# Two attention layers on one core: waits and order at both ends, and the output of every second late batch normalised by DVE alone

## What was changed

- Step LATE and every second batch behind it (21, 23, 25, 27, 29, 31) go through DVE's turn_and_normalise, so o_turn, o_back and ACT's two copies fall away for batches 21, 23, 25 and 27. DVE's way uses the weights in another row order (W_O1T), and the bias of V comes in ahead, in bias_o1.
- The product of V's bias and the output weights, which TensorE added twice at the end (with_bias), is made once at the start (project_bv) and added to the residual by POOL.
- Start: v_aug's third buffer is cleared by POOL in place of DVE, bv_wide is made by ACT in place of DVE, W_O1 is loaded with the first weights, and biased_x(0) moves from step 1 to step 2 (the other calls likewise two steps later).
- End: values(30) no longer waits for o_n of batch 29 and stands behind attn_out(14) and turn(31, 1); the pieces after step 31 are reordered; the output of group 14 is made by ACT in place of DVE and stored ahead of group 15.
- The bank of the last turn changes one step earlier (late(n + 1)), with its waits.

```diff
@@ names of batches
-        TURNED = [*range(NB), LAST - 2, LAST]
+        LATE = NB + 5
+        TURNED = [*range(NB), *range(LATE, N, 2)]
-            return D_ps[1] if r == 3 and late(n) else E_ps
+            return D_ps[1] if r == 3 and late(n + 1) else E_ps
@@ sync
-            for G in range(NG - 5, NG - 2):
+            for G in range(NG - 5, LAST_G):
                 store(G)
             for b in range(2):
                 sp.wait_ge(s_y_last, b + 1)
...
-            store(NG - 2)
@@ tensor: values, turn
-                if by_dve(n - 1):
+                if by_dve(n - 1) and n < LAST - 1:
                     pe.wait_ge(s_on, n)
...
+                if r == 3 and n == LATE - 1:
+                    pe.wait_ge(s_y, NORM_IN_D0 - NG0)
...
-                elif r == 1 and n == LATE:
-                    pe.wait_ge(s_y, NORM_IN_D0 - NG0)
...
-                    pe.wait_ge(s_exp, UN * n + (2 if late(n) else 3))
+                    pe.wait_ge(s_exp, UN * n + (2 if late(n + 1) else 3))
@@ tensor: attn_out, bias
+                    if G < NG - 2 and by_dve(2 * G + 1):
+                        pe.wait_ge(s_aTt, turned_by_dve(2 * G + 1))
...
+                    w_o1 = W(W_O1T if by_dve(2 * G + b) else W_O1)
...
-            def with_bias(out, g, b):
-
-                pe.wait_ge(s_bv, 2)
+            def residual(out, g, b):
                 mm(out, ident[:], x3b_all[:, g, half(b)], start=True, stop=False)
-                mm(out, bv_wide[:, 1], W(W_O1), start=False, stop=False)
...
-                pe.wait_ge(s_bv, 1)
-                mm(O_ps[:, half(2)], bv_wide[:, 0], W(W_O), start=True, stop=True).then_inc(s_bo, 1)
+                pe.wait_ge(s_bv, 2)
+                for k, w_o in enumerate((W_O, W_O1)):
+                    last = mm(O_ps[:, half(2 + k)], bv_wide[:, k], W(w_o), start=True, stop=True)
+                last.then_inc(s_bo, 1)
@@ tensor: late_step
-                if n > LATE:
+                if n > LATE and by_pe(n - 3):
                     o_back(n - 3)
                 turn(n - 1, 2)
-                if n > LATE:
-                    turn(n - 1, 3)
+                turn(n - 1, 3)
                 if n == LAST:
                     turn_xn2(m - 4)
                 values(n - 2)
-                if n == LATE:
-                    turn(n - 1, 3)
                 if n == LAST:
                     turn(n, 0)
+                    attn_out(NG - 2)
+                    turn(n, 1)
                     values(n - 1)
-                    turn(n, 1)
                     return
...
-                o_turn(n - 2)
+                if by_pe(n - 2):
+                    o_turn(n - 2)
@@ tensor: behind step 31
             turn(LAST, 2)
+            of_29 = sum_at(NG - 2)[:, half(1)]
+            residual(of_29, LAST_G - 1 - NG0, 1)
+            turn(LAST, 3)
             o_turn(LAST - 1)
-            attn_out(NG - 2)
-            of_29 = sum_at(NG - 2)[:, half(1)]
-            with_bias(of_29, LAST_G - 1 - NG0, 1)
-            turn(LAST, 3)
             attn_out_turned(LAST - 2, of_29, s_OP)
             values(LAST, (0,))
             o_back(LAST - 1)
             values(LAST, (1,))
             attn_out_30()
             pe.wait_ge(s_exp, UN * N)
-            with_bias(last_sum(1), LAST_G - NG0, 1)
+            residual(last_sum(1), LAST_G - NG0, 1)
@@ scalar
             def start():
+                for k, n in enumerate((BV, BV1)):
+                    A(bv_wide[:, k], ident[:], ACT.Identity, bias=col(n), scale=0.0).then_inc(s_bv, 1)
                 xn_out(0)
...
                     exps(n, 0)
+                    exps(n, 1)
                     o_out(n - 1)
-                    exps(n, 1)
                     return
...
             norm_b(NG - 2)
+            xn2_out(NG - 2)
             y_last(0)
             y_last(1)
@@ vector
+                V.tensor_copy(bias_o1[:, 0], rep[:, R_BO1])
+                V.tensor_tensor(bias_o1[:, 1], O_ps[:, half(3)], rep[:, R_BO1], ALU.add)
                 V.tensor_tensor(bias_og[:], O_ps[:, half(2)], rep[:, R_BO], ALU.add).then_inc(s_bsum, 1)
...
-                V.memset(v_aug[:, RV - 1], 0.0).then_inc(s_ones2, 1)
-                dve.wait_ge(s_ones2, 1)
-                V.memset(v_aug[:, RV - 1, :, :, :, HD], 1.0).then_inc(s_ones2, 1)
-                dve.wait_ge(s_ident, 2)
-                for k, n in enumerate((BV, BV1)):
-                    V.tensor_scalar(bv_wide[:, k], ident[:], 0.0, col(n), ALU.mult, ALU.add).then_inc(s_bv, 1)
                 k_first_out(0, D_ps[1][:, half(0)])
...
-                normalise(n - 2)
+                if by_dve(n - 2):
+                    turn_and_normalise(n - 2)
+                else:
+                    normalise(n - 2)
...
             norm_last(0)
             norm_last(1)
-            y_whole()
@@ gpsimd
-                for ring in range(RV - 1):
+                for ring in range(RV):
                     G_.memset(v_aug[:, ring], 0.0).then_inc(s_ones, 1)
...
-                if first_layer(m) and m > 0:
-                    biased_x(m)
+                if first_layer(m - 1):
+                    biased_x(m - 1)
...
-                if n == 1:
-                    pool.wait_ge(s_bsum, 2)
-                    biased_x(0)
```

More of the change, by code:

```diff
@@ L32 @@
 R_BO, R_BG, R_B2, R_BO1, NREP = 0, 1, 2, 3, 4
-W_K, W_Q, W_V, W_G, W_O, W_1, W_2, W_Q1, W_K1, W_V1, W_O1, W_O1T, NW = 0, 1, 2, 3, 4, 5, 9, 13, 14, 15, 16, 17, 18
+W_K, W_Q, W_V, W_G, W_O, W_O1, W_1, W_2, W_Q1, W_K1, W_V1, W_O1T, NW = 0, 1, 2, 3, 4, 5, 6, 10, 14, 15, 16, 17, 18
 def build(nc, x, ctxT, mask, w, vecs, rows, out):
@@ L47, in build @@
         s_vecs, s_rows, s_vec_ready = sem("vectors_loaded"), sem("rows_loaded"), sem("vectors_scaled")
-        s_ident, s_zero, s_ones, s_ones2 = sem("ident_made"), sem("kbd_zeroed"), sem("v_aug_set"), sem("v_aug_2_set")
+        s_ident, s_zero, s_ones = sem("ident_made"), sem("kbd_zeroed"), sem("v_aug_set")
         s_S, s_max, s_sub = sem("scores_ready"), sem("max_ready"), sem("max_subtracted")
@@ L83, in build @@
         bias_og = sb("bias_og", [128, 128])
+        bias_o1 = sb("bias_o1", [128, 2, 128])
         expo = sb("expo", [128, 2])
@@ L145, in build @@
         turned_by_pe = lambda n: n + 1 - turned_by_dve(n)
-        LATE = NB + 5
         late = lambda n: n >= LATE
@@ L203, in _ @@
             load_w(W_V, 1, s_w_v)
-            load_w(W_G, 2, s_w_go)
+            load_w(W_G, 3, s_w_go)
             load_mask(1)
@@ L466, in attn_out @@
                         mm(bank[:, half(b)], ident[:], x3b_all[:, G - NG0, half(b)], start=True, stop=False)
-                        last = mm(bank[:, half(b)], aT[:, G % 2, b], W(W_O1), start=False, stop=True)
+                        last = mm(bank[:, half(b)], aT[:, G % 2, b], w_o1, start=False, stop=True)
                     else:
-                        last = mm(bank[:, half(b)], aT[:, G % 2, b], W(W_O1), start=True, stop=True)
+                        last = mm(bank[:, half(b)], aT[:, G % 2, b], w_o1, start=True, stop=True)
                 if G < NG - 2:
                     last.then_inc(s_OP, 1)
-            def with_bias(out, g, b):
-                pe.wait_ge(s_bv, 2)
+            def residual(out, g, b):
                 mm(out, ident[:], x3b_all[:, g, half(b)], start=True, stop=False)
-                mm(out, bv_wide[:, 1], W(W_O1), start=False, stop=False)
             def attn_out_turned(n, out, done):
@@ L719, in v_out @@
                 if any_group(G):
-                    if G < RV - 1:
+                    if G < RV:
                         act.wait_ge(s_ones, 2 * G + 2)
-                    elif G == RV - 1:
-                        act.wait_ge(s_ones2, 2)
                     else:
@@ L788, in late_step @@
                     exps(n, 0)
+                    exps(n, 1)
                     o_out(n - 1)
-                    exps(n, 1)
                     return
-                o_out(n - 2)
+                if by_pe(n - 2):
+                    o_out(n - 2)
                 if odd:
@@ L951, in norm_last @@
                                 ).then_inc(s_xn_last, 1)
[L953 to L958, removed]
             def sum_x3(g):
@@ L1133, in biased_x @@
                 pool.wait_ge(s_xn, g + 1)
+                if g == 0:
+                    pool.wait_ge(s_bsum, 2)
                 xs = x_all[:, 2 * g:2 * g + 2]
@@ L1144, in biased_x3 @@
                 pool.wait_ge(s_x3, g + 1)
-                G_.tensor_tensor(grouped(x3b_all[:, g]), grouped(x3[:, g % 2]), per_row(rep[:, R_BO1]), ALU.add).then_inc(s_x3b, 1)
+                G_.tensor_tensor(grouped(x3b_all[:, g]), grouped(x3[:, g % 2]), bias_o1[:] if by_dve(NB + 2 * g + 1) else per_row(rep[:, R_BO1]), ALU.add
+                                 ).then_inc(s_x3b, 1)
             def norm_12():
@@ L1239, in _laid_out @@
     turned = lambda a: a.reshape(2, 4, 2, 8, -1).transpose(1, 0, 2, 3, 4).reshape(128, -1)
```

(4 more changed lines are left out.)

## The computation

```
tgt1 = layer_norm(x, g1, be1)
x1   = x + attn(tgt1, tgt1, mask) @ Wo.T + bo + (ctx @ Wg.T + bg)
x2   = x1 + relu(layer_norm(x1, g2, be2) @ W1.T + b1) @ W2.T + b2

Q = x2 @ Wq.T + bq ;  K, V = ctx @ Wk.T + bk, ctx @ Wv.T + bv     # layer 1, no mask
out = layer_norm(softmax(Q K^T / sqrt(8)) V @ W_o.T + b_o + x2) * ln_gamma + ln_beta
```

## Where the time went without the edit

| | |
|---|---|
| median of 3 runs | 231.41 us (231.2 to 231.5) |
| profiled execution | 231.37 us, span 229.5 us |
| PE busy over the span | 215.3 us (94%) |
| PE busy from 80 to 130, from 180 to 210 and from 210 to 222 us | 50.00 of 50, 30.00 of 30, 10.32 of 12 us |
| DVE busy over the span; from 180 to 210 us | 176.4 us (77%); 25.66 of 30 us |
| POOL busy over the span | 178.1 us (78%) |
| chain that ended last, by engine | PE 79%, POOL 7%, DVE 5% |

### One profiled run, no edit

One profiled execution on the slowest core, in us unless ns is written; L12 is line 12 of the kernel. 1 busy time (PEld: TensorE's weight loads), 2 busy tenths in 40 slices (PEclk: granted clock), 3 DMA queues, 4 the chain that ended last, 5 costly groups with the idle time before them and its releaser, 6 DMA issues.

```text
span 229.5 us, 7365 instructions
## 1 busy us (share of the span) xinstructions
PE 215.3 (94%) x2370; PEld 165.4 (72%) x2370; DVE 176.4 (77%) x1301; ACT 143.7 (63%) x314; POOL 178.1 (78%) x229
## 2 busy tenths in 40 slices
PE   6797988999999999999999999999999999999781
PEld 6575666777798777977779777786677777777560
DVE  3897888978788786985859855676678887888672
ACT  2565558576685767755666557766666586866441
POOL 3689989897979979797795966777877878789911
PEclk9999999999999999999999999999999999999997
DMA  6207172000000000000000000000000101000002
GB/s 190 75 19 220 40 220 106 16 1 26 0 3 24 3 23 4 4 23 1 26 0 3 24 3 16 11 3 27 3 24 9 40 16 34 20 31 3 23 5 90
DMA packets 7814, 8.09 MB, mean 35 GB/s; under 512 B 1632, under 2 KB 7136, under 8 KB 7776
## 3 DMA queue, kind: packets, MB, share of 16 engines
q1 hardware_dynamic: 7488, 7.35, 10.0%
q10 hardware_dynamic: 288, 0.27, 0.4%
HBM read 4.60 MB, written 1.05 MB: 25 GB/s over the span
## 4 chain that ended last, share of the span: by engine, by line
PE 79%; POOL 7%; DVE 5%; issue 2%; DMA 2%; SPq 1%; ACT 1%; POOLq 0%; ACTq 0%
PE E L301 15%; PE S L256 13%; PE O L280 11%; PE D L430 6%; POOL t_sb L1105 5%; PE D L301 4%; PE S L301 4%; PE D L413 3%; PE D L422 3%; PE D L373 3%; PE D L374 2%; PE D L400 2%; PE O L464 1%; PE O L463 1%; DVE t_sb L836 1%
## 5 line engine op out<-in xcount | busy, mean ns | idle before, releaser
L1105 POOL TENSOR_TENSOR t_sb<-t_sb,mx 128x512 f32<-128x512 f32 x128 | 130.3, 1040 | 29.6 <-DVE t_sb L836 16.9
L636 ACT ACTIVATE p_sb<-E 128x512 f32<-128x512 f32 x85 | 50.7, 597 | 47.9 <-PE E L301 46.9
L836 DVE TENSOR_SCALAR_CACHE_REDUCE t_sb<-S 128x128 f32<-128x128 f32 x256 | 55.8, 286 | 17.5 <-PE S L256 17.5
L834 DVE CUSTOM_DVE_ANT_0 t_sb<-S,mb 128x128 f32<-128x128 f32 x256 | 56.4, 284 | 8.7 <-PE S L256 8.6
L301 PE MATMUL E<-ident,t_sb 128*128 128x128 f32 x340 | 53.0, 278 | 3.0 <-ACT p_sb L636 3.0
L301 PEld LDWEIGHTS E<-ident,t_sb 128*128 128x128 f32 x340 | 37.6, 141 | 23.7 <-POOL t_sb L1105 16.5
L256 PE MATMUL S<-kbd,q_sb 32*128 32x512 f32 x256 | 36.5, 639 | 0.6 <-ACT kbd L694 0.5
L280 PE MATMUL O<-p_sb,v_aug 128*32 128x128 f32 x960 | 32.4, 276 | 0.0
L280 PEld LDWEIGHTS O<-p_sb,v_aug 128*32 128x32 f32 x960 | 24.4, 109 | 6.1 <-issue 5.8
L834 DVE DVE_READ_ACCUMULATOR2_ANT mx<- 128x1 f32 x256 | 21.3, 83 | 0.0
L836 DVE DVE_READ_ACCUMULATOR t_sb<-S 128x1 f32 x256 | 21.3, 83 | 0.0
(11 more groups left out here) (160 smaller groups left out, 354.0 us busy)
## 6 DMA issues: line engine op xcount, KB each, us to landing
kbd<-k_sb SPq DMA_DIRECT2D x60, 32.0 KB, 1.8
x_all<-in_x SPq DMA_DIRECT2D x8, 128.0 KB, 2.8
m_all<-in_mask SPq DMA_DIRECT2D x8, 128.0 KB, 3.2
cT<-in_ctxT SPq DMA_DIRECT2D x2, 512.0 KB, 5.4
out_dram<-y_out SPq DMA_DIRECT2D x7, 128.0 KB, 1.9
wT<-in_w SPq DMA_DIRECT2D x1, 512.0 KB, 6.2
wT<-in_w SPq DMA_DIRECT2D x1, 320.0 KB, 5.7
rep<-in_rows ACTq DMA_DIRECT2D x1, 256.0 KB, 4.0
```

The source lines that it names most:

```text
L636: A(p_sb[:, u % RP], turn_bank(n, r)[:], ACT.Exp).then_inc(s_exp, 1)
L834: last = V.tensor_tensor_reduce(t, s, mb[:, n % 2], 1.0, -3.4e38, ALU.add, ALU.max, top)
L836: last = V.tensor_scalar(t, s, 1.0, None, ALU.mult, ALU.max, accum_out=top)
L1105: G_.tensor_tensor(t, t, mx[:, u % RT].unsqueeze(2).to_broadcast([128, UH, S]), ALU.subtract).then_inc(s_sub, 1)
```

## A guess before measuring

The prediction took TensorE to bound the late steps, with the chain through ACT, DVE and POOL at the start and DVE at the end. Gains of 0.9 + 1.4 + 2.0 = 4.3 us gave 227.1 us, range 225.5 to 229.3.

## Timing with the edit

The edit saved 1.4% of the run time.

The changed kernel took 227.86 us (median of 4 runs, 227.29 to 228.69) against 231.31 us for the kernel before in the same comparison: 0.986 of it, with a 95% interval of 0.982 to 0.990, or 3.45 us less.

What follows compares the result with a forecast made beforehand.

Steps and rivals of the forecast that it cites:

- The end: After the last scores: TensorE's 1.68 us wait for o_n of batch 29 goes, and stores are reordered; together 2.0 us less.
- The late steps: Batches 21, 23, 25, 27 drop o_turn and o_back from TensorE: 1.9 us, less 0.5 us taken back, leaving 1.4 us.
- The start: Up to the first scores and step 1: about 0.6 us from DVE's relief plus 0.3 us from POOL's, 0.9 us less.
- The store term: At the end: storing group 14 before group 15 takes the last 0.43 us issue off the end.
- 0.5 us back for DVE in step 29: Late steps: DVE, with added block transposes and statistics in step 29, should hold TensorE up; 0.5 us of gain taken back.
- the forecast 0.6: At the start: without DVE's clearing and bias spreading, ACT's copies gate the first scores, about 0.6 us earlier.
- taking the bias addition (biased_x) off POOL in step 1: At the start, step 1: moving this addition off POOL gives perhaps 0.3 us more.
- The other side: Late steps: DVE becomes the bound, TensorE waits some 1 us in each of five steps, about 232.2 us; chance of slower 0.04.

## Afterwards

### Why the prediction was right in its sum, and where its terms missed

The forecast was 4.3 us less, 227.1 us, in a range of 225.5 to 229.3; measured were 3.45 us less, 227.86 us. The main cause of the gain is the end: from the last scores to the end of the span the changed kernel takes 16.98 us in place of 19.56, 2.58 us less. Much of that is a wait of TensorE for DVE that the change drops: put back alone, it costs 0.72 us, and dropped in the kernel before, with one turn of batch 31 pulled ahead of it, it saves 1.0 us. The late steps gave 0.85 us and a reordered step 21 about 0.5. The start gave 0.1 to 0.2 us against the profiled execution of the kernel before, and cost about 1.5 us in the executions in which TensorE's clock fell.

- **The end, forecast 2.0 us, measured 2.58.** TensorE stood 1.68 us for o_n of batch 29 (DVE's division) and no longer does. The forecast had DVE's turn of batch 31 come 1.6 us earlier by this; counted from the last scores it came 1.78 us earlier. With the wait dropped and batch 31's second turn pulled ahead alone, in the kernel before, 1.22 us of it came; with the wait alone put back in the changed kernel, 0.84 was lost. What this leaves of the 1.78, 0.56 us, goes with the other edits there (the bias product gone from the stream, the order of the pieces) and was not split further. From DVE's turn of batch 31 to the end of the span it is 7.64 us in place of 8.44. The store term was too small: 0.43 us forecast, 0.67 found by making and storing the output of group 14 last again (0.81 in the profiles, of which 0.14 were turns at a lower granted clock in that execution; 0.67 too in the medians, 227.96 against 227.29 us). The forecast counted the issue; the last transfer is also half as large now and lands 0.2 us sooner.
- **The late steps, forecast 1.4 us, measured 0.85.** That DVE can take the four batches was right. The mis-sized term is what the removed pieces are worth: 4 x 0.48 = 1.9 us was the sum of their rows in the chain. Taking o_back (0.26 us) out shortens an even step by 0.10 to 0.12 us, because the turn behind the scores then takes 0.59 us in place of 0.44; the same chain gave o_back only 0.11 us in step 20, where it does not follow the scores. Taking o_turn (0.22 us) out shortens steps 23 and 25 by 0.17 to 0.18 us, and steps 27 and 29 by 0.05 and 0.02, because TensorE there waits 0.21 and 0.22 us for POOL's subtraction. The forecast took 0.5 us back for DVE in step 29. That reason was wrong: step 29 lost 0.15 us against steps 23 and 25, and step 27 lost 0.12, to POOL, which starts its subtractions there behind an inverse root that waits for ACT's norm of the group before. With the four batches on TensorE again steps 22 to 30 took 49.51 us, as before the change, and the kernel 227.93 us, 0.64 more than the changed one.
- **Step 21, not forecast, about 0.5 us.** The turn of batch 20's last quarter now stands ahead of values(19), so ACT's exponential and, behind it, its copy of the output are out of the way. Before, TensorE stood 0.30 us for that copy and 0.15 us for the K blocks of batch 22, which come by DMA. The two profiled executions differ by 0.69 us in this step (5.75 and 5.06), but a part of this is when the K blocks landed: with the old order the step took 5.53 us in another profile without that wait, and with the new order 5.06 to 5.30 us in six, 5.30 where TensorE stood 0.17 us for the K blocks again. Without that wait on either side it is 0.47 us. The gain stayed when the four batches went back to TensorE. This reading is of the traces; the order of that step was not tried alone.
- **The start, forecast 0.9 us, measured 0.1 to 0.2 at full clock.** No execution of the changed kernel at full clock was profiled; three kernels that differ from it only in the late steps or at the end started the scores of batch 21 at 154.46, 154.60 and 154.63 us, against 154.68 in the kernel before. (In a second profile of the old start, with other edits at the end, it was 155.25: the first scores stood at 10.45 us there, and DVE had waited 0.75 us for the second group of x. So the gain depends on when the first transfers land.)

  The first scores came 0.5 to 0.8 us earlier (9.07 to 9.39 us in six profiles, against 9.87), near the forecast 0.6, since DVE's clearing and bias spreading no longer stand ahead of its K copies.

  But the forecast priced only what the change takes from DVE, not what it adds: two more matmuls for the bias product in step 0, which grew from 4.87 to 5.00 us in the same kernels, and a copy and an addition for bias_o1 (0.42 and 0.28 us), which moved the sum of two SBUF rows to 15.14 us, 0.04 us behind the start of POOL's subtraction; before, it stood 0.16 us ahead of one. It took 1.14 us in place of 0.29 (1.01 to 1.11 in four more profiles with this start), the first maximum of batch 1 came 1.94 us behind its scores in place of 1.16, and step 1 took 6.47 us in place of 5.92 (read at full clock from the kernel with the four batches back on TensorE, which has the same start).

  By the Trainium skill, SBUF — State Buffer, "Who interferes with whom", a DVE instruction with two SBUF inputs contends with a POOL instruction that reads SBUF, and the later one blocks fully; the trace agrees, with DVE's end at 16.28 and POOL's at 16.14 us, and in the four more profiles DVE ended 0.15 us behind POOL each time. With the sum and the copy moved to DVE's idle time ahead of the K copies, step 1 took 5.92 us and the kernel 226.46 us, 0.979 of the kernel before; the copy's share was not split off. The forecast gave 0.3 us to taking the bias addition (biased_x) off POOL in step 1; POOL made it at 22.51 us, in step 2, and step 2 is 0.22 us shorter without it (6.00 in place of 6.22 us).
- **The clock, not forecast.** In 3 of 10 executions of the changed kernel the mean granted clock was 0.986 to 0.987, and they took 228.69 us in the median against 227.29. Two of the three were profiled: TensorE, 2.44 and 2.48 us busy from 16 to 20 us, ran at 1.2 GHz from about 19.5 to about 23 us, and step 1 grew from 6.47 to 7.75 us in one and 7.83 in the other. The Trainium skill, TensorE: Matmul & The Clock Gate, "Part 1: The HAM clock gate", says that the throttled state is the default and that activity releases the throttle; the traces agree as to the order, idle time first and half clock after it, but three other kernels with the same start and nearly the same idle time (2.55 and 2.56 us busy) kept full clock, and none of their twelve executions was below a mean of 0.990, so what decides is not shown. That idle time causes the fall is therefore not shown. With the sum and the copy moved, all four executions were at 0.991 or more, too few to say that the move prevents the fall.
- **The other side.** The strongest way to a slower time was said to be DVE as the bound of the late steps, for about 232.2 us. It did not come: DVE was busy 27.76 us of the 30 from 180 to 210 us, against 25.66, and TensorE's idle time there, 0.43 us, was ended by POOL.

Summed at full clock, by stretches of profiled executions: 0.1 or 0.2 for the start, 0.47, 0.85 and 2.58, or 4.0 to 4.1 us of span. The seven executions of the changed kernel with a mean clock of 0.991 and more had a median of 227.29 us, 4.0 us below the kernel before. The forecast of 4.3 us came near this from two terms that were too large (start and late steps), one that was too small (the end) and one that was missing (step 21), and the executions with the fall of the clock brought the measured gain down to 3.45 us. That the errors nearly cancelled is luck; the end as the largest term is not.

### What to carry to other kernels

A row of 0.2 us taken out of a full engine's stream is not 0.2 us of time: look in the same trace for a step that lacks the piece, or has it at another place, and take the difference. When an edit moves a DVE operation with two SBUF inputs, look at what POOL does at its new place; an addition of 0.29 us, with a copy beside it, cost its step 0.55 us, and the medians differ by 0.83 (227.29 and 226.46 us). At the end of a kernel, order the stores so that the last one is the smallest and nothing is issued behind it: here that alone was 0.67 us. Compare several executions before a stretch is called shorter: the same start varied by 0.3 us and the same step 21 by 0.24.

### What the runs showed of the hardware that was not expected

- A DVE addition of 128x128 f32 with both inputs in SBUF took 1.14 us beside a POOL subtraction that had started 0.04 us ahead of it, and 0.29 us where it started ahead of the subtraction. In four more profiles with the same start it took 1.01, 1.01, 1.01 and 1.11 us and ended 0.15 us behind the subtraction.
- In the kernel before, a bias spreading on DVE (one SBUF input, SBUF output) took 1.30 us instead of 0.25 beside POOL's clearing of 1.24 us, and ended at 9.72, just after POOL's 9.64 us. The K copies behind it on DVE ended at 9.72 too, and the first scores started at 9.87. The Trainium skill, SBUF — State Buffer, "Who interferes with whom", names one-input operations such as this tensor_scalar as ones that can enter a mode that uses both ports and then contend with POOL; the two ends agree with it. A second profile with this start shows the same: 1.34 us, with ends at 10.29 and 10.22 us.

The rows of the kernel before, DVE and then POOL:

```profile
8.25 0.25 DVE L1006 TENSOR_SCALAR bv_wide<-ident,vec 128x128 f32<-128x128 f32 x1
...
8.42 1.30 DVE L1006 TENSOR_SCALAR bv_wide<-ident,vec 128x128 f32<-128x128 f32 x1
```

```profile
8.40 1.24 POOL L1161 MEMSET v_aug<- 128x1312 f32 x1
```

- One program fell to two groups of times: 3 of its 10 executions took 1.40 us more in the median. The two of these three that were profiled had TensorE's clock at half for some 3.4 us (worked out from the granted clock of their stretches of 2 us).
- The same transposes cost TensorE 0.15 us more when they came first behind the scores (0.59 us in place of 0.44), and so did o_back (0.26 in place of 0.11 us).
